# Two recurrences written out in full, and a block's loads issued in quarters

## The diff under test

Both loops are replaced by written-out passes on every engine that runs them. In the last recurrence SyncE's transfers change order too: a quarter of the wx load, the store of a quarter and a quarter of the t2 load are issued together, and the wx quarter waits for an early token of that quarter of the block.

```diff
@@ LSTM
-        def each_pair(eng, body, joint):
-            for p in range(LO):
-                if p in JOINT:
-                    joint(p)
-                else:
-                    body(p, p)
-            with eng.Fori(LO, HI) as p:
-                body(p, LO)
-            for p in range(HI, PAIRS):
+        def each_pair(body, joint):
+            for p in range(PAIRS):
                 if p in JOINT:
                     joint(p)
                 else:
                     body(p, p)
@@ last recurrence
-        def each_pair(eng, body):
-            for q in range(2):
-                body(q, q, q == 0, False)
-            inner = BLOCKS - 4
-            with eng.Fori(0, ROUNDS) as i:
-                for k in range(inner // ROUNDS):
-                    body(inner // ROUNDS * i + 2 + k, k % 2, False, False)
-            for q in range(2):
-                body(BLOCKS - 2 + q, q, False, q == 1)
+        def each_block(body):
+            for T in range(BLOCKS):
+                body(T, T % 2, T == 0, T == BLOCKS - 1)
@@ SyncE; load_wx, load_t2 and store now issue one group g each
-            def body(T, q, first, last):
-                if not first:
-                    store(T - 1, 1 - q)
-                if not last:
-                    load_t2(T + 1, 1 - q)
-                if not isinstance(T, int) or T + 2 < BLOCKS:
-                    sp.wait_ge(s_norm, T + 1)
-                    load_wx(T + 2, q)
+            def body(T, q, first, last):
+                more = T + 2 < BLOCKS
+                if more:
+                    sp.wait_ge(s_norm, T + 1)
+                for g in range(GR):
+                    if more:
+                        sp.wait_ge(s_y, RT * T + RC * g + 3)
+                        load_wx(T + 2, q, g)
+                    if not first:
+                        store(T - 1, 1 - q, g)
+                    if not last:
+                        load_t2(T + 1, 1 - q, g)
```

More of the change, by code:

```diff
@@ L511, in joint @@
                             load(p, q, c)
-            each_pair(sp, body, joint)
+            each_pair(body, joint)
             sp.dma_start(A.w[:, :], wqkv).then_inc(A.s["w"], 16)
@@ L548, in joint @@
                         store(p, q, c)
-            each_pair(pool, body, joint)
+            each_pair(body, joint)
         @block.tensor
@@ L629, in joint @@
                             mm.then_inc(s_gates[0], 1)
-            each_pair(pe, body, joint)
+            each_pair(body, joint)
         @block.scalar
@@ L676, in joint @@
                     nc.scalar.activation(tanhc[:, :, rows], cell[:, :, slots], ACT.Tanh).then_inc(s_act[0], 1)
-            each_pair(act, body, joint)
+            each_pair(body, joint)
         @block.vector
@@ L767, in joint @@
                     nc.vector.tensor_tensor(hsum[:, :, nr], h[:, :, nr], h[:, :, ns], ALU.add).then_inc(s_cell[0], 1)
-            each_pair(dve, body, joint)
+            each_pair(body, joint)
     return s_st
@@ L2328 @@
 FILL = 512
-ROUNDS = 2
 def recurrence_phase(nc, sems, t2, wx, wx_stats, ffn_v_t, gamma, beta, out):
@@ L2395, in _ @@
                 sp.sem_inc(s_out[q], 16 * GR)
-            def load_wx(T, q):
-                for g in range(GR):
-                    sp.dma_start(wxb[q][:, 4 * g:4 * g + 4, :], wx[4 * g:4 * g + 4, :, bass.ds(T * RT, RT)].rearrange("b c t -> c b t")
-                                 ).then_inc(s_wx[q], 16)
-            def load_t2(T, q):
-                for g in range(GR):
-                    sp.dma_start(t2b[q][:, 4 * g:4 * g + 4, :], t2[4 * g:4 * g + 4, bass.ds(T * RT, RT), :].rearrange("b p c -> p b c")
-                                 ).then_inc(s_t2[q], 16)
@@ L2422, in _, with load_wx, load_t2 @@
[L2422 to L2426, removed]
+            def load_wx(T, q, g):
+                sp.dma_start(wxb[q][:, 4 * g:4 * g + 4, :], wx[4 * g:4 * g + 4, :, bass.ds(T * RT, RT)].rearrange("b c t -> c b t")
+                             ).then_inc(s_wx[q], 16)
+            def load_t2(T, q, g):
+                sp.dma_start(t2b[q][:, 4 * g:4 * g + 4, :], t2[4 * g:4 * g + 4, bass.ds(T * RT, RT), :].rearrange("b p c -> p b c")
+                             ).then_inc(s_t2[q], 16)
@@ new lines, in store @@
+            def store(T, q, g):
+                sp.wait_ge(s_sum, SUM0 + GR * T + g + 1)
+                sp.dma_start(out[4 * g:4 * g + 4, bass.ds(T * RT, RT), :].rearrange("b p c -> p b c"), sums[q][:, 4 * g:4 * g + 4, :]
+                             ).then_inc(s_out[q], 16)
+            def body(T, q, first, last):
+                more = T + 2 < BLOCKS
+                if more:
+                    sp.wait_ge(s_norm, T + 1)
+                for g in range(GR):
+                    if more:
[5 more added lines that the diff above has]
+                        load_t2(T + 1, 1 - q, g)
@@ L2427, in _ @@
+            for T in range(2):
+                for g in range(GR):
+                    load_wx(T, T, g)
+            for g in range(GR):
+                load_t2(0, 0, g)
+            each_block(body)
+            for g in range(GR):
+                store(BLOCKS - 1, 1, g)
             for q in range(2):
@@ L2456, in normalise @@
             def normalise(T, q):
-                dve.wait_ge(s_wx[q], 16 * GR * (T // 2 + 1) if isinstance(T, int) else 8 * GR * (T - q) + 16 * GR)
-                if not isinstance(T, int) or T >= 2:
+                dve.wait_ge(s_wx[q], 16 * GR * (T // 2 + 1))
+                if T >= 2:
                     dve.wait_ge(s_pre, CHUNKS * (T - 1))
@@ L2477, in _ @@
             normalise(0, 0)
-            each_pair(dve, body)
+            each_block(body)
             add(BLOCKS - 1, 1)
@@ L2541, in _ @@
                 lay(0, 0, 0, piece)
-            each_pair(pe, body)
+            each_block(body)
             pe.wait_ge(s_y, TOK + 1)
@@ L2554, in body @@
                     nc.scalar.activation(y[q][:, u, :], acc[u // RC % 2][:, u % RC, :], ACT.Sigmoid).then_inc(s_y, 1)
-            each_pair(act, body)
+            each_block(body)
 WEIGHTS = ["wf0", "uf0", "bf0", "wf1", "uf1", "bf1", "wi", "ui", "bi", "wo", "uo", "bo", "wc", "uc", "bc"]
```

## The computation

```python
def col_step(carry, cols):                      # 64 x 64 cells, 16 images
    f0 = sigmoid(pf0 + h_u @ uf0); f1 = sigmoid(pf1 + h_l @ uf1)
    hsum = h_u + h_l
    it = sigmoid(pi + hsum @ ui); ot = sigmoid(po + hsum @ uo)
    cp = tanh(pc + hsum @ uc)
    c = f0 * c_u + f1 * c_l + it * cp
    h = ot * tanh(c)
...
def step(yt, wx_t):                             # 4,096 tokens, 16 images
    yt = sigmoid(wx_t + yt @ Vt)
    return (yt, yt)
t = t + ys
```

## Baseline

| | |
|---|---|
| Median of 3 runs | 6,138.11 us (6,130.87 to 6,140.42) |
| Profiled execution | 6,141.54 us, span 6,139.9 us, mean granted clock 0.973 |
| Instructions | 218,886 |
| TensorE busy | 5,411.7 us (88%) |
| ScalarE busy | 3,195.0 us (52%) |
| VectorE busy | 2,953.7 us (48%) |
| Instruction queues q8 and q14 | 11.65 + 2.23 MB |
| Sigmoids of the last recurrence | 4,096, from 3,830.4 to 6,132.0 us |

### Profiler output for the unedited kernel

One profiled execution on the slowest core, in us unless ns is written; L12 is line 12 of the kernel. 1 busy time (PEld: TensorE's weight loads), 2 busy tenths in 40 slices (PEclk: granted clock), 3 DMA queues, 4 the chain that ended last, 5 costly groups with the idle time before them and its releaser, 6 DMA issues. The chain is left out here.

```text
span 6139.9 us, 218886 instructions
## 1 busy us (share of the span) xinstructions
PE 5411.7 (88%) x89728; PEld 3294.7 (54%) x89728; DVE 2953.7 (48%) x7658; ACT 3195.0 (52%) x9222; POOL 1817.5 (30%) x2146
## 2 busy tenths in 40 slices
PE   5599999997899998789999997888888888888888
PEld 4499888996566665654555443333333333333333
DVE  8577666774777775458888886000000000000000
ACT  5455555564666665358888885333333333333333
POOL 2000000002877774248888886000000000000000
PEclk7799999998999999999999998999999999999999
DMA  8731111225777773347777775011111211111111
GB/s 352 282 108 60 56 56 63 76 84 179 238 232 230 217 230 103 94 127 219 220 219 223 217 219 151 26 44 46 44 46 44 60 45 46 44 46 44 46 46 44
DMA packets 857415, 756.44 MB, mean 123 GB/s; under 512 B 71024, under 2 KB 732528, under 8 KB 853360
## 3 DMA queue, kind: packets, MB, share of 16 engines
q1 hardware_dynamic: 840784, 640.78, 35.0%
q0 software_dynamic: 14208, 101.45, 4.1%
q10 hardware_dynamic: 1440, 0.33, 0.0%
HBM read 425.72 MB, written 308.45 MB: 120 GB/s over the span
## 5 line engine op out<-in xcount | busy, mean ns | idle before, releaser
L2554 ACT ACTIVATE f_y<-f_acc 128x16 f32<-128x16 f32 x4096 | 753.7, 184 | 1548.1 <-PE f_acc L2523 1548.1
L2523 PEld LDWEIGHTS f_acc<-f_y,f_vT 128*32 128x32 f32 x32768 | 647.0, 108 | 1493.0 <-ACT f_y L2554 1482.2
L2523 PE MATMUL f_acc<-f_y,f_vT 128*32 128x16 f32 x32768 | 1048.1, 193 | 297.9 <-issue 9.5
L2512 PE MATMUL f_junk<-f_idle 128*32 128x512 bf16 x12368 | 1228.4, 377 | 2.0 <-issue 1.9
L2470 DVE TENSOR_TENSOR f_sum<-f_turned,f_t 128x512 f32<-128x512 f32 x128 | 88.6, 692 | 1758.6 <-PE f_turned L2505 1758.5
L2230 DVE TENSOR_REDUCE o_m<-o_bank_l 128x8 f32<-128x512 f32 x512 | 329.4, 685 | 183.7 <-PE o_bank_l L2008 182.3
L533 POOL DMA_DIRECT2D hidden<-l_h x48 | 36.2, 756 | 1200.0 <-DVE l_hsum L733 973.3
L2512 PEld LDWEIGHTS f_junk<-f_idle 128*32 128x32 bf16 x12368 | 368.9, 99 | 2.2 <-issue 2.2
L1170 ACT ACTIVATE a_p<-a_s 128x512 f32<-128x512 f32 x512 | 264.2, 602 | 149.6 <-PE a_s L1055 149.6
L656 ACT ACTIVATE l_gate<-l_pf,l_bf 128x256 f32<-128x256 f32 (+7 forms) x512 | 202.3, 446 | 240.2 <-PE l_pf L583 215.8
L2188 ACT ACTIVATE o_p<-o_bank_s 128x512 f32<-128x512 f32 x512 | 264.4, 602 | 84.8 <-PE o_bank_s L2029 84.8
(11 more groups left out here) (280 smaller groups left out, 11906.8 us busy)
## 6 DMA issues: line engine op xcount, KB each, us to landing
o_v<-vals SPq DMA_DIRECT2D x256, 272.0 KB, 3.4
a_hid<-hidden SPq DMA_DIRECT2D x112, 520.0 KB, 4.7
hidden<-l_h POOLq DMA_DIRECT2D x48, 1040.0 KB, 6.2
skew<-gn_skew POOLq DMA_DIRECT2D x8, 6144.0 KB, 23.2
l_x<-skew SPq DMA_DIRECT2D x46, 1024.0 KB, 5.2
vals<-a_v SPq DMA_DIRECT2D x128, 272.0 KB, 3.5
gn_x<-in_x SPq DMA_DIRECT2D x16, 2048.0 KB, 15.5
a_xin<-in_x SPq DMA_DIRECT2D x128, 256.0 KB, 4.5
```

What stands on the lines that cost most here:

```text
L2512: nc.tensor.matmul(junk[rows, :], idle[:, 0:QUAD], idle[:, :], start=True, stop=True)
L2523: mm = nc.tensor.matmul(acc[k % 2][rows, t, :], vT[:, rows], before, start=False, stop=True, skip_group_check=True)
L2554: nc.scalar.activation(y[q][:, u, :], acc[u // RC % 2][:, u % RC, :], ACT.Sigmoid).then_inc(s_y, 1)
```

## Measured

| | before | after |
|---|---|---|
| Median | 6,139.21 us (7 runs, 6,130.87 to 6,140.42) | 6,120.35 us (7 runs, 6,113.42 to 6,126.13) |
| Span of the profiled execution | 6,139.9 us | 6,124.4 us |
| LSTM, first to last two-chain tanh | 998.9 us | 987.1 us |
| Last recurrence, first to last sigmoid | 2,301.6 us | 2,288.9 us |
| From the one to the other, not touched | 2,465.8 us | 2,472.9 us |

A forecast was written before the change was run, and what follows sets the result against it. TensorE bounds the first recurrence; in the last, steps times step time, no engine full. 11.6 + 8.9 + 1.5 = 22.0 us off 6,138.1 gives 6,116 us, 8 times in 10 between 6,106 and 6,128.

The forecast's parts named there:

- The LSTM's three jumps: First recurrence, bounded by TensorE: removing three jumps back regains 55 missing matmuls at 0.21 us each, 11.6 us.
- The last recurrence's jump: Last recurrence: removing its one jump back regains 16 missing steps of 0.557 us, 8.9 us, clock dip included.
- The loads in quarters: Last recurrence: shorter bursts of loads remove some TensorE stalls for want of instructions, 1 to 2 us, an estimate.
- The branch and the registers: Loops written out: waits on registers become waits on constants, which gives nothing, as undisturbed steps take the same.
- The longer program fetches no more: Instruction queues: the loop's instructions were already fetched on every pass, 13.88 MB for 218,886 instructions, so no added fetch.
- The way to the other side: Last recurrence: 30 blocks with loads each stall about 1 us, 30 us against 20.5, about 6,148 us; chance of slower 0.05.

## Looking back

### Why the prediction was right in sum and missed in one term

The change made the kernel 19 us faster, ratio 0.997 (0.9959 to 0.9982): 6,120.35 us, where 6,116 was forecast. The main cause is that engines no longer stand without instructions. At a jump back they stood for several us each time: the three jumps of the LSTM cost 11.8 us and the one of the last recurrence 8.3. Beside a burst of loads TensorE stood now and then for about a microsecond, some 6 us in all.

**The LSTM's three jumps, forecast 11.6 us: right.** The forecast counted the matmuls missing from three slices of 20 us (55 of them, 0.21 us each). The stage went from 998.9 to 987.1 us, 11.8 less, and written out alone, with nothing else changed, it took the same 987.1 us. Over all profiled kernels it took 997.6 to 1,000.2 us looped, in six, and 987.1 us written out, in five. Before, ScalarE had waited 24.2 us in three pauses of about 8 us; TensorE, which bounds the stage, worked on from its queue for a part of each. So the missing matmuls were the right thing to count, and the 24.2 us would have been twice too much.

**The last recurrence's jump, forecast 8.9 us: right, a little high.** The forecast took all 16 steps missing from the 200 us around it. A block of 128 steps took 71.47 us where nothing disturbed it, and the two blocks around the jump took 8.3 us more than two such. With six jumps in place of one the stage took only 30.7 us more, 6.1 a jump, but that kernel no longer had the small pauses beside the bursts; by the blocks around them its jumps cost 7.5 us each. A part of this belongs to the burst of loads in flight: with six jumps and the loads in quarters a jump cost 5.9 us in the mean and its first pause 3.4 us, where that pause was 5.0 with the burst; with one jump and quarters it cost 7.4.

**The loads in quarters, forecast 1 to 2 us: the step that missed.** In the kernel before, five blocks away from the jump lost 5.9 us beside their bursts. With the loops kept, quarters alone made the stage 7.3 us shorter (2,301.6 to 2,294.3): these pauses went, and the jump's became shorter. The forecast priced only the 2.2 us that one stretch of 200 us showed. It also took for granted that writing the loop out would not bring new pauses. It did. In the changed kernel with the old order of loads put back, the stage took 2,300.9 us, against 2,288.9 with quarters: 12 us, and the kernel's ratio was 0.9988 (0.9978 to 0.9998) in place of 0.997. These two intervals just overlap, so it is the stage, and the packets below, that show the difference. With the LSTM written out, the stage took 2,300.1 us looped and 2,300.9 us written out while the loads came in one burst. The jump's saving was lost again to late instructions.

How much a burst costs depends on where TensorE's instructions lie. In the written-out kernels a block takes 13 packets of instructions of 16.4 KB each, so they arrive at the same places in every block. The burst starts the one that falls into it about 2 us late (1.3 us after the block's first sigmoid in place of 0.9 us before it), and whether TensorE then stops depends on how soon it needs it. With the old order of loads and the LSTM left looped, the last recurrence written out took 2,289.3 us, so there the burst cost almost nothing. 160 instructions that compute nothing, put ahead of the stage in the kernel that took 2,300.9 us, brought 8.6 of the 12 us back; with quarters the same 160 changed it by 0.2 us. The Trainium skill (Advanced Engine Details and Errata, ISA Cache) gives the instruction cache lines of 16 KB, 256 instructions. The packets of the queue that carries TensorE's agree with it at 16.4 KB; those of the other instruction queue were 8.2 KB (2.23 MB in 272).

**A longer block, not in the forecast.** The forecast took an undisturbed step to be the same in and out of the loop. All steps but one are, at 558 ns; the last step of a block took 618 ns wherever the last recurrence was written out, with or without quarters and with the LSTM in either form. That gives 1.8 us back. Which instruction takes the 60 ns is open.

**The branch and the registers.** The forecast put nothing down to register waits, and 127 of the 128 steps of a block agree, though the program runs 10,679 instructions fewer. The Trainium skill (Advanced Engine Details and Errata, Control Flow Timing) gives a compare-and-branch about 108 ns; five jumps by that would be under 1 us, and the stage lost 30.7 us for five more. What costs is the wait for instructions behind the branch: in the first pause at each of six jumps a packet of TensorE's instructions starts, 0.6 us in with quarters and 1.8 to 2.8 us in with the burst.

**The longer program fetches no more: right.** The two instruction queues moved 13.88 MB before and 13.33 MB after.

**The way to the other side, that four bursts a block would meet the fetch more often, 6,148 us: it did not come.** From 3,850 us on, the chain of waits of the changed kernel has a single pause put down to missing instructions above 0.3 us, and that one is 0.32 us. Each packet of instructions starts within 1.2 us of the same place in all of the blocks 2 to 28.

**The sum was near in part by luck.** Against 22.0 us forecast the two stages gave 24.5 and the medians 19. The small pauses were worth about 5 us more than forecast; the longer block took 1.8 back, and the stages between the two took 7.1 us more.

**What is open.** The untouched stages between the two took 2,465.8 us before and 2,472.9 after in the profiled executions. Over all profiled kernels they took 2,457.9 to 2,470.8 us with the LSTM looped and 2,468.4 to 2,476.2 us with it written out; in three of these kernels the matmuls added ahead of the last recurrence are in this time. That fits a few us given back there, perhaps by the same shift of instructions, and was not tried. Nor did a run settle by itself why another shift, by 96 instructions and in the kernel with the LSTM looped, the last recurrence written out and the burst kept, cost 1.7 us of the stage and not the 11 expected. There the late packet could hold up the eighth step of a block, in the kernel of 2,300.9 us the seventh, and all but one of the pauses were before matmuls that nobody reads, outside the chain.

### What to carry to other kernels

Where a stage is a chain with no slack, count the steps of a stretch with the loop's jump against one without: the difference is what a written-out loop saves, if nothing new delays the instructions. Count the small pauses over the whole stage too, and not in one stretch of it. Transfers and instructions share the DMA engines, so spread a burst of 2 MB over the block before judging an unrolled loop; without that, unrolling may be worth nothing, or look good by luck of alignment. Two versions that differ by 10 us there should be tried once more with their instructions shifted, before one is preferred.

### What the runs showed of the hardware

- A jump back cost 5.9 to 8.3 us of a stage in which TensorE and ScalarE alternate (7.5 in the mean of six jumps with loads in flight, 5.9 in the mean of six with quarters), and 3.9 us in one where TensorE was full and had a queue (11.8 us for three).
- Nearly every jump in the last recurrence shows two pauses: one of 3.4 us in the mean (5.0 us beside a burst) and, 4 to 7 us after it began, one of 1.8 to 2.0 us. The second was not expected. In the kernel with only the LSTM written out the jump shows a single pause, of 4.74 us.
- Behind a jump the granted clock was half of full for 6.8 to 10.2 us, and a step took 614 ns in place of 558.
- A burst of loads that kept the 16 DMA engines nearly full for over 8 us started a packet of TensorE's instructions about 2 us late. TensorE stopped only where the packet came later than it was needed, by 0 to 1.7 us.
- Code without effect matters: with the loads in one burst, 160 instructions without effect moved a stage of 2,300 us by 8.6 us.
